# Routed rows that carry their shares, and routed results added to layer 1's tokens by accumulating DMAs

**Trace summary.** One profiled execution on the slowest core, in us unless ns is written; L12 is line 12 of the kernel. 1 busy time (PEld: TensorE's weight loads), 2 busy tenths in 40 slices (PEclk: granted clock), 3 DMA queues, 4 the chain that ended last, 5 costly groups with the idle time before them and its releaser, 6 DMA issues.

```text
span 1578.3 us, 25639 instructions
## 1 busy us (share of the span) xinstructions
PE 1078.2 (68%) x8813; PEld 721.5 (46%) x8813; DVE 964.2 (61%) x2140; ACT 720.2 (46%) x1204; POOL 454.6 (29%) x444
## 2 busy tenths in 40 slices
PE   3766667766642799999204547586887778787875
PEld 1444434544321699899101214353545445454454
DVE  4574464665556477877615557577767767767433
ACT  2332232333343577777101336364646555655552
POOL 1134644653566000000564252406051510000000
PEclk9788878788766899999655659798988979888787
DMA  7513513321222798987534142414142321111100
GB/s 287 193 51 146 187 67 120 133 81 40 81 93 93 235 334 299 313 301 264 177 100 110 51 129 65 128 45 123 39 117 69 112 79 43 42 42 33 42 22 14
DMA packets 108140, 193.42 MB, mean 123 GB/s; under 512 B 21488, under 2 KB 46704, under 8 KB 107504
## 3 DMA queue, kind: packets, MB, share of 16 engines
q1 hardware_dynamic: 89584, 141.44, 27.0%
q0 software_dynamic: 18432, 50.36, 9.9%
HBM read 98.66 MB, written 79.95 MB: 113 GB/s over the span
## 4 chain that ended last, share of the span: by engine, by line
PE 21%; DVE 16%; issue 5%; another core or an unknown queue 4%; ACT 2%; DVEq 2%; DMA 1%; SPq 1%; ACTq 0%
PE bank L357 11%; DVE row_max L1753 5%; PE bank L1561 4%; PE bank L1517 3%; DVE x_tok L1707 3%; DVE spikes L1813 2%; PE bank L1477 2%; DVEq L1705 1%; PE bank L1500 1%; DVE mixed L1771 1%; DVE hid_lo L1804 1%; PE bank L383 1%; DVE spikes L1810 1%; DVE stats L1693 1%
## 5 line engine op out<-in xcount | busy, mean ns | idle before, releaser
L1753 DVE TENSOR_REDUCE row_max<-bank 128x2 f32<-128x512 f32 x256 | 164.9, 684 | 134.2 <-PE bank L1477 82.6
L1026 POOL DMA_INDIRECT xs<-w_hi,slot_row x192 | 196.7, 1024 | 117.6 <-DVE slot_row L906 62.1
L1856 POOL DMA_INDIRECT y_in<-ys,y_row x168 | 172.5, 1027 | 188.5 <-DVE x_tok L1707 141.1
L1625 ACT ACTIVATE prob<-bank 128x512 f32<-128x512 f32 x256 | 138.3, 589 | 90.5 <-PE bank L1500 58.4
L357 PE MATMUL bank<-xf_hi,w_hi 128*128 128x256 f16 (+1 forms) x320 | 114.3, 357 | 36.3 <-DVE xf_lo L1798 28.0
L1477 PE MATMUL bank<-k_stack,q_stack 48*128 48x256 f16 x512 | 58.4, 311 | 100.5 <-DVE row_max L1753 78.7
L357 PE MATMUL bank<-xf_hi,w_lo 128*128 128x256 f16 (+1 forms) x320 | 114.3, 357 | 2.3 <-issue 1.5
L357 PE MATMUL bank<-xf_lo,w_hi 128*128 128x256 f16 (+1 forms) x320 | 115.0, 359 | 1.1 <-issue 1.1
L1866 POOL TENSOR_TENSOR rstd_f<-var_eps_f,minus_half 128x2 f32<-128x2 f32 x16 | 15.0, 937 | 345.8 <-DVE var_eps_f L1698 345.7
L1883 POOL DMA_INDIRECT y_in<-ys,y_row x24 | 23.3, 972 | 256.4 <-issue 256.4
L357 PE MATMUL bank<-xt_tile,w_routed 128*128 128x256 f16 x768 | 95.2, 274 | 0.0
(11 more groups left out here) (214 smaller groups left out, 2799.8 us busy)
## 6 DMA issues: line engine op xcount, KB each, us to landing
row_tile<-xs SPq DMA_DIRECT2D x128, 256.0 KB, 3.6
ys<-y_tile SPq DMA_DIRECT2D x128, 256.0 KB, 3.4
xs<-zeros SPq DMA_DIRECT2D x32, 256.0 KB, 4.6
w_routed<-in_weights_r SPq DMA_DIRECT2D x4, 2048.0 KB
inverse<-den_mid SPq DMA_DIRECT2D x64, 128.0 KB
ctx_t<-in_ctx SPq DMA_DIRECT2D x8, 512.0 KB
ct_mid<-ct SPq DMA_DIRECT2D x8, 512.0 KB
ct<-ct_mid SPq DMA_DIRECT2D x8, 512.0 KB
```

The source lines that it names most:

```text
L1026: nc.gpsimd.indirect_dma_start(xs[:, :], bass.IndirectOffsetOnAxis(slot_row[p][:, tt, k:k + 1], axis=0), x_row[g % 3][:, tt, :, :].rearran ...
L1625: nc.scalar.activation(prob[:, h % NPR, :, :], seconds.bank((n, h))[:, :], ACT.Exp, scale=float(HD) ** -0.5).then_inc(seconds.reader((n, h ...
L1753: V.tensor_reduce(row_max[n % PAIR][:, :, m, j], firsts.bank((n, 2 * j + m))[:, :].rearrange("p (q k) -> p q k", q=2), AX_X, ALU.max).then ...
L1856: nc.gpsimd.indirect_dma_start(y_in[:, k, tt, :], None, ys[:, :], bass.IndirectOffsetOnAxis(y_row[:, g * TT + tt, k:k + 1], axis=0)) \
```

**Starting point.**

| | before |
|---|---|
| median of three executions | 1583.79 us (1582.92 to 1583.98) |
| the profiled execution | 1580.07 us |
| its span | 1578.3 us |
| its mean granted clock of PE | 0.815 |
| PE busy | 1078.2 us, 68% |
| DVE busy | 964.2 us, 61% |
| ACT busy | 720.2 us, 46% |
| POOL busy | 454.6 us, 29% |
| instructions | 25639 |

**Computes.**

```python
x = x + tanh(g_xattn[0]) * retention(layernorm(x), ctx)        # xPos, decay mask
n = layernorm(x)
topk_idx, topk_w = router(n)          # 32 experts in 8 groups, 6 of the best 4 groups
topk_w = 2.5 * topk_w / (topk_w.sum(-1) + 1e-20)
combine = zeros(T, 32).at[rows, topk_idx].add(topk_w)
h = relu(einsum('th,eih->tei', n, up_w)) ** 2 * combine[:, :, None]
moe_out = einsum('tei,ehi->th', h, down_w)
shared = relu(n @ shared_up.T) ** 2 @ shared_down.T
x = x + tanh(g_ffn[0]) * (moe_out + shared)
x = x + tanh(g_xattn[1]) * attention16(layernorm(x), ctx)      # 16 heads of 16
x = x + tanh(g_ffn[1]) * spikes(layernorm(x)) / 5              # 5 steps
```

**Change tried.** It touches all three blocks.

- A routed row becomes 288 float32 places: the 512 float16 values in the first 256, and behind them the token's 32 expert shares (`x_share`). `xs`, `zeros`, the row tiles and the transfers grow with it.
- `weigh` writes `combine` straight into `x_share` and no longer picks six shares; it moves from slot 97 to 87, and the first `send` of a group waits for it (`weighed`).
- The table of the tiles has a third column, the expert's number. POOL copies, per pair, the share of the tile's expert out of the loaded rows into `row_share`; SP waits for that copy before it loads the buffer again, and the two evictions wait for it. Each eviction becomes two of 128x256 with a share per partition as scale.
- In layer 1 `add_routed` is no longer DVE's. POOL issues 24 indirect DMAs per group that add the rows of `ys` into `x_tok`. The first on a 128-token tile waits for the load of `x_tok`, every other for the one before on the same tile. Those of group g+1 stand at slots 13 to 30.25 of turn g, behind `power_x`. `moments_x` waits for them all. `y_in` and `share` are gone.
- The start of layer 1 fills `k_stack` with three whole memsets, and PE waits for the presets only ahead of its first mix.

The diff, cut to its core:

```diff
@@ -48,6 +48,7 @@
+ROW_COLS = D + EXPERTS
@@ -277,10 +277,10 @@
-        tab = sb("tab", [P, 2], to=layer0)
-        tab_row = sb("tab_row", [1, 2, TILES], I32, layer0)
+        tab = sb("tab", [P, 3], to=layer0)
+        tab_row = sb("tab_row", [1, 3, TILES], I32, layer0)
...
-        zeros = sb("zeros", [P, TILE * 2 * D // P], F16, layer0)
+        zeros = sb("zeros", [P, TILE * ROW_COLS // P], to=layer0)
@@ -400,8 +400,14 @@
-            x_row = [w1_hi[:, n * 2 * TT * D:(n + 1) * 2 * TT * D].rearrange("p (t n d) -> p t n d", t=TT, n=2)
-                     for n in range(3)]
+            x_rows = [w1_hi[:, n * 2 * TT * ROW_COLS:(n + 1) * 2 * TT * ROW_COLS].bitcast(F32) for n in range(2)] \
+                + [sb("x_rows2", [P, TT * ROW_COLS], to=first)[:, :]]
+            x_whole = [r.rearrange("p (t c) -> p t c", t=TT) for r in x_rows]
+            x_row = [r.bitcast(F16).rearrange("p (t c) -> p t c", t=TT)[:, :, 0:2 * D]
+                     .rearrange("p t (n d) -> p t n d", n=2) for r in x_rows]
+            x_share = [r[:, :, D:] for r in x_whole]
@@ -434,7 +438,7 @@
-            RANK_AT, SLOT_AT, WEIGH_AT, SEND_AT, X_OUT_AT = 88, 91, 97, 93, 99
+            RANK_AT, SLOT_AT, WEIGH_AT, SEND_AT, X_OUT_AT = 88, 91, 87, 93, 99
@@ -914,15 +918,8 @@
-                    V.tensor_tensor(combine[:, :, :], chosen[:, :, :],
-                                    total[:, :].unsqueeze(2).to_broadcast([P, TT, EXPERTS]), ALU.mult)
-                    done(V.tensor_tensor(picked[:, :, :, :],
-                                         slot[:, :, :].unsqueeze(2).to_broadcast([P, TT, TOP_K, EXPERTS]),
-                                         slot8[:, :, 0:TOP_K].unsqueeze(3).to_broadcast([P, TT, TOP_K, EXPERTS]),
-                                         ALU.is_equal))
-                    done(V.tensor_tensor(picked[:, :, :, :], picked[:, :, :, :],
-                                         combine[:, :, :].unsqueeze(2).to_broadcast([P, TT, TOP_K, EXPERTS]), ALU.mult))
-                    done(V.tensor_reduce(share[:, tts, :], picked[:, :, :, :], AX_X, ALU.add))
+                    V.tensor_tensor(x_share[g % 3], chosen[:, :, :],
+                                    total[:, :].unsqueeze(2).to_broadcast([P, TT, EXPERTS]), ALU.mult).then_inc(weighed.sem, 1)
@@ -988,6 +985,7 @@
+                    V.tensor_scalar(tab[:, 2:3], whose[:, :], float(EXPERTS - 1), None, ALU.min)
@@ -1022,9 +1020,10 @@
                         pool.wait_ge(row_low.sem, row_low.at(g, 0))
+                        pool.wait_ge(weighed.sem, weighed.at(g, 0))
                         pool.wait_ge(slotted.sem, slotted.at(g, 0))
                     nc.gpsimd.indirect_dma_start(xs[:, :], bass.IndirectOffsetOnAxis(slot_row[p][:, tt, k:k + 1], axis=0),
-                                                 x_row[g % 3][:, tt, :, :].rearrange("p n d -> p (n d)"), None) \
+                                                 x_whole[g % 3][:, tt, :], None) \
                       .then_inc(sent[g % 3], 16)
@@ -1046,7 +1045,9 @@
-            rows = [sb(f"row_tile{b}", [P, 2, 2, 2 * D], F16, second) for b in range(NR)]
+            rows = [sb(f"row_tile{b}", [P, 2, 2, ROW_COLS], to=second) for b in range(NR)]
+            NS = 6
+            row_share = sb("row_share", [P, NS, 2, 2], to=second)
@@ -1095,6 +1097,7 @@
                         wait(sp, rows_full[1], n - NR + 1)
+                        wait(sp, shared_out, n - NR + 1)
                         for j in range(2):
@@ -1191,8 +1194,11 @@
                         wait(act, stored[tile % NO], 16 * (tile // NO))
-                        nc.scalar.activation(y[:, tile % NO, :, :].rearrange("p h d -> p (h d)"), y_bank[tile % NY][:, :],
-                                             ACT.Copy).then_inc(y_done[0], 1)
+                        act.wait_ge(shared_out, tile // 2 + 1)
+                        for h in range(2):
+                            ins = nc.scalar.activation(y[:, tile % NO, h, :], y_bank[tile % NY][:, h * D:(h + 1) * D], ACT.Copy,
+                                                       scale=row_share[:, tile // 2 % NS, 0, h:h + 1])
+                        ins.then_inc(y_done[0], 1)
                     if n % 8 == 1 and n // 8 < PIECES1:
@@ -1243,8 +1249,11 @@
-                        V.tensor_copy(y[:, tile % NO, :, :].rearrange("p h d -> p (h d)"), y_bank[tile % NY][:, :]) \
-                         .then_inc(y_done[1], 1)
+                        dve.wait_ge(shared_out, tile // 2 + 1)
+                        for h in range(2):
+                            ins = V.tensor_scalar(y[:, tile % NO, h, :], y_bank[tile % NY][:, h * D:(h + 1) * D],
+                                                  row_share[:, tile // 2 % NS, 1, h:h + 1], None, ALU.mult)
+                        ins.then_inc(y_done[1], 1)
@@ -1254,6 +1263,22 @@
+            @block.gpsimd
+            def _(pool):
+                sets = [[pool.alloc_register(f"expert{n}_{i}") for i in range(BATCH_TILES)] for n in range(2)]
+                pool.wait_ge(tab_in, 1)
+                expert_of = []
+                for n in range(PAIRS):
+                    if 2 * n % BATCH_TILES == 0:
+                        expert_of += entries(pool, 2, 2 * n // BATCH_TILES, sets, EXPERTS - 1)
+                    pool.wait_ge(rows_loaded[n % NR], 32 * (n // NR + 1))
+                    for j in range(2):
+                        wait(pool, y_done[j], n - NS + 1)
+                    for j in range(2):
+                        ins = nc.gpsimd.tensor_copy(row_share[:, n % NS, j, :].unsqueeze(2),
+                                                    rows[n % NR][:, j, :, bass.ds(expert_of[2 * n + j] + D, 1)])
+                    ins.then_inc(shared_out, 1)
@@ -1300,8 +1324,8 @@
-            MOE_AT = (0, 2, 4, 6, 8, 10)
...
+            GATHER_AT = NORM_X + 2
@@ -1506,6 +1529,8 @@
+                    if (n, i) == (0, 0):
+                        pe.wait_ge(preset, 2)
@@ -1577,7 +1602,6 @@
-                pe.wait_ge(preset, 2)
@@ -1697,20 +1721,9 @@
-                def add_routed(k):
-                    dve.wait_ge(y_got[k], 16 * TT * (g + 1))
-                    if k == 0:
-                        dve.wait_ge(x_in[g % NXT], 16 * (g // NXT + 1))
-                    dve.drain()
-                    for tt in range(TT):
-                        ins = V.scalar_tensor_tensor(out=x_tok[g % NXT][:, tt, :], in0=y_in[:, k, tt, :],
-                                                     scalar=share[:, g * TT + tt, k:k + 1], in1=x_tok[g % NXT][:, tt, :],
-                                                     op0=ALU.mult, op1=ALU.add)
-                    ins.then_inc(moe.sem, 1)
                 def moments_x():
-                    dve.wait_ge(moe.sem, moe.at(g, TOP_K - 1))
+                    for s in y_added:
+                        dve.wait_ge(s, 16 * TOP_K * (g + 1))
                     if g > 0:
@@ -1820,8 +1833,7 @@
-                steps = ([(MOE_AT[k], add_routed, k) for k in range(TOP_K)]
-                         + [(NORM_X, moments_x), (NORM_X + 4, shift_x)]
+                steps = ([(NORM_X, moments_x), (NORM_X + 4, shift_x)]
@@ -1839,23 +1851,24 @@
-                    for m in range(2):
-                        ins = V.memset(t[64 * m + 32:64 * m + 64, :, :], SM)
+                    ins = V.memset(t[:, :, :], SM)
...
+            def add_routed(pool, g, k, tt):
+                if k == 0:
+                    pool.wait_ge(x_in[g % NXT], 16 * (g // NXT + 1))
+                else:
+                    pool.wait_ge(y_added[tt], 16 * (TOP_K * g + k))
+                nc.gpsimd.indirect_dma_start(x_tok[g % NXT][:, tt, :], None, ys[:, :],
+                                             bass.IndirectOffsetOnAxis(y_row[:, g * TT + tt, k:k + 1], axis=0),
+                                             compute_op=ALU.add).then_inc(y_added[tt], 16)
...
-                def gather(g, k, tt):
-                    if tt == 0:
-                        wait(pool, moe.sem, moe.at(g - 1, k))
-                    nc.gpsimd.indirect_dma_start(y_in[:, k, tt, :], None, ys[:, :],
-                                                 bass.IndirectOffsetOnAxis(y_row[:, g * TT + tt, k:k + 1], axis=0)) \
-                      .then_inc(y_got[k], 16)
@@ -1868,7 +1881,8 @@
-                    steps += [(MOE_AT[k] + 1 + tt / TT, gather, g + 1, k, tt) for k in range(TOP_K) for tt in range(TT)]
+                    steps += [(GATHER_AT + 3 * k + .75 * tt, add_routed, pool, g + 1, k, tt)
+                              for k in range(TOP_K) for tt in range(TT)]
@@ -1880,9 +1894,7 @@
-                        nc.gpsimd.indirect_dma_start(y_in[:, k, tt, :], None, ys[:, :],
-                                                     bass.IndirectOffsetOnAxis(y_row[:, tt, k:k + 1], axis=0)) \
-                          .then_inc(y_got[k], 16)
+                        add_routed(pool, 0, k, tt)
@@ -1942,7 +1954,7 @@
```

(2 more changed lines are left out.)

18 lines of the change are left out of this document (7 added, 11 removed).

**Predicted.** PE was taken to bound the routed tiles, hand-overs layer 1's steady turns, with PE waiting for DVE in layer 0. Terms +2.9 − 21 + 1.4 + 3 − 16 − 7.5 − 27 = −64 gave 1516, plus 3.7: 1520 us, range 1476 to 1570.

**Effect.** The edit saved 2.8% of the run time.

The changed kernel takes 1533.97 us (median of four runs, 1532.56 to 1535.53) against 1583.36 for the kernel before (median of four, 1568.95 to 1583.98): a ratio of 0.9718 by the record of all runs (0.9688 of the two medians), interval 0.967 to 0.9766. It is faster, as forecast, but by 49 us where 64 were forecast; 1533.97 lies inside the range. The profiled execution is the one of 1532.56 us, span 1530.8.

What follows compares the result with a forecast made beforehand.

Steps and rivals of the forecast that it cites:

- Zeros: Layer 0: longer zero stores take SP's queue 26.5 us instead of 23.55 and delay ACT's load; +2.9 us.
- Weigh: Layer 0: three operations dropped, six moved ahead of the ranks; −21 us over seven groups, +1.4 in the last.
- Routed tiles: Tiles: PE stays the bound; halved evictions cost ACT 0.59 us more a pair, slips make +3 us.
- Start of layer 1: Group 0's accumulating gathers in six rounds of 5.1 us, first power_x at 805 instead of 821.17; −16 us.
- Turn 1: Layer 1: group 2's gathers now stand behind the power instead of ahead of it; −7.5 us.
- The adds: Layer 1: DVE's adds, 41 us of the chain over six turns, vanish; two thirds gained, −27 us.
- Stalls: Waits for an "unknown queue", 68 us of the chain, stay since there are as many gathers; 0, bounds −40 to +30.
- Later turns: Layer 1: 16 gathers ahead of the first power_f on POOL are covered unless a round exceeds 8 us; 0.
- Slow rounds: Rival, layer 1: accumulating rounds last beyond 9.6 us, so the kernel is slower, 1597 us at 10; chance 0.14.
- The stalls go with the bursts: Rival: links space the gathers, so 40 of the 68 us of unknown waits go; 1480 us; chance 0.17.
- The adds are replaced: Rival, layer 1: other hand-overs as long replace DVE's adds, the turn stays at 86 us; 1547 us; chance 0.21.
- It doesn't do what it says: Rival: gathers still come in one burst behind power_x, weigh only changes places on PE's path; 1541 us; chance 0.05.

Runs made afterwards that it cites:

- moved: The kernel before with only its gathers, still plain and added on DVE, moved behind power_x of the turn before; 1627.34 us, ratio 1.0285.
- narrow: The kernel after with routed rows of 256 float32 places again, shares left out, so routed results differ from the reference; 1537.71 us, ratio 0.9718.
- noadd: The kernel after with plain gathers in place of accumulating ones, same waits and places, so the sum is left out; 1617.99 us, ratio 1.0225.
- before_copy2: The kernel before with two small POOL copies behind each layer 0 scatter (not the last group's) and each gather of layer 1's turns; 1527.3 us, 0.9643.
- copy2: The kernel after, complete, with two small POOL copies behind each layer 0 scatter except in the last group; 1473.77 us, ratio 0.9304.
- paced: noadd with two small POOL copies behind each layer 0 scatter and each plain gather; 1465.5 us, ratio 0.9301.

**Why the prediction was right or wrong.**

**Zeros: right.** SP's queue took 26.06 us (26.5 forecast) and ACT's load came 2.1 us later than before (47.32 to 49.43); 2.9 forecast.

**Weigh: wrong, the step that failed.** The wait it went by did vanish: 44.3 us of PE's waiting for w_hi came down to 3.8. But the layer lost. The prediction took the stretch behind the ranks for the one that sets the turn ("behind L925 everything is 4.82 earlier"), because PE waited there: the 4.82 brought nothing, while the 1.72 "ahead of it" was paid in full. That shows in the kernels without copies. There POOL stands idle ahead of a group's second power and waits for DVE's var_eps; in six of the eight groups the six kept operations now stand ahead of that on DVE. A timeline of one turn before (POOL alone)

```profile
269.14 1.04 POOL L1009 TENSOR_TENSOR rstd<-var_eps,minus_half 128x4 f32<-128x4 f32 x1 [4.61 <-DVE var_eps L765]
```

and of one turn of the kernel after (DVE and POOL):

```profile
273.70 0.28 DVE L915 SCALAR_TENSOR_TENSOR chosen<-e_out,score 128x128 f32<-128x128 f32 x1
...
278.21 0.17 DVE L769 TENSOR_SCALAR var_eps<-moments 128x4 f32<-128x4 f32 x1
...
278.46 1.03 POOL L1007 TENSOR_TENSOR rstd<-var_eps,minus_half 128x4 f32<-128x4 f32 x1 [5.99 <-DVE var_eps L769]
```

From the start of POOL's last step on rot_k to that power are 5.57 to 5.94 us in these groups before, and 7.29 to 7.65 after: 9.9 us in all six. moved, with the old weigh, shows the times of before, narrow and noadd, with the new one, those of after. So 9.9 of the measured 17.3 are the six operations, near the prediction's bound of +12 ("all six on the path, nothing gained"), and some 2 are the zeros; the other 5 lie within the 14 by which equal code differed, and that they belong to the change is not shown. With copies (before_copy2 to copy2) the layer loses 7.6, zeros included, in place of −21 + 1.4 + 2.9: there POOL no longer waits ahead of its second power, and the turn runs over slot_row, the scatters and the next power. The three dropped operations stood behind slot_row, beside that loop; that the later slot_row is due to the six kept ones, which now stand ahead of it, is argued from their order on DVE. That the added wait for weighed costs nothing was right at slot 87: the sends wait for slot_row.

**Routed tiles: right, with one size off.** +1.5 for +3, less than the 4 by which equal code differs (243.3 after, 247.3 noadd), and PE at 157.05 of 160. A half takes ScalarE 475 ns and VectorE 478, in the groups of the window from 580 to 740 of the kernel after (count, busy us, mean ns):

```profile
L1254 DVE TENSOR_SCALAR y_tile<-bank,row_share 128x256 f32<-128x256 f32 x88 | 38.3, 478 | 0.0
L1199 ACT ACTIVATE y_tile<-bank,row_share 128x256 f32<-128x256 f32 x90 | 37.7, 475 | 0.0
```

I had taken 588, from an SBUF source. The Trainium skill's 172 cycles and one per element (VectorE: DVE Perf Modes, "The TRN2 errata") gave an estimate of 0.36; the row lies between the two. narrow, with the halves and without the bytes, took the time of before.

**Start of layer 1: right sign, mis-sized.** −7.2 (54.0 into the layer instead of 61.2) for −16. The failed term is the round: 4 × 1.28 = 5.1 took a plain gather's issue for that of an accumulating one, which is 1.85, so a round is 7.4, and six rounds are 13.8 us longer than forecast. 5.4 us for x_tok's load (778.81 to 784.21), 42.6 for the issues, 3.9 to the reader and 2.2 for the moments make 54.0. The moments, for which 5.9 stood in the sum, gave 3.7 of it back. What an accumulate costs lies in POOL's issue; from the last issue to the reader were 3.87 us (826.77 to 830.64), 3.44 for a plain one. The estimate of 6.9 from the Trainium skill's two source reads (Collectives: The Full Stack, "The bandwidth ceiling: the fold count and why AG ≠ RS ≠ AR") is not borne out: the landing did not double. That 6.9 lies nearer to the measured round of 7.4 than 5.1 does is luck, since the round is POOL's issue.

**Turn 1: right, in part by luck.** 49.9 us from power_x to power_x instead of 55.6: −5.8 for −7.5. The wait behind group 2's gathers is gone, as forecast. But the turn is now POOL's, where 24 issues of 1.85 are 44; with the prediction's rounds it would not have been, so the size is in part luck.

**The adds: right in sign, the size open. Stalls: wrong.** Steady turns came to 76 us, not to 80 to 82. With plain gathers behind power_x, leaving the adds out takes layer 1 from 862.2 (moved) to 826.0 (noadd). These 36 us lie within the forecast's 14 to 41, but they are one execution of each, with late time of 210 and 193, and the two also differ in what a gather waits for. The other parts, against before: the place costs 43.9 (moved), the place without the adds and with plain gathers still costs 7.7 (noadd), spacing in the old place gives 6.4 (before_copy2). Place, no adds and spacing together give 66 to 77 (after 752.0, paced 741.7). So together the steps are worth more than the sum of their parts, and the forecast priced them apart, with the stalls at 0. What failed there is the count: the number of gathers stayed, and the 68 us of "unknown queue" in the chain went. It went in the runs where POOL issues them further apart. At 1.25 apart, with work beside them, plain gathers bring late waits; the accumulating ones, slower to issue, bring none. And the earlier trace rows holds layer 1 alone: the 165 us of late time in layer 0 stood in no term. How much of the steady turn's fall from 84 (before_copy2) to 76 (paced) is the adds and how much the place wasn't tried.

**Later turns: right, but for one.** The round of 7.4 stays under the 8 that were free: power_f runs 28.2 us after power_x (1084.08 to 1112.28), 25.1 before. In five turns it does stand behind the gathers on POOL, for 1.8 to 3.5 us in four of them, and there shift_f still comes 4.0 to 5.5 us after it. In the first of them it stood 11.8 us, and shift_f followed at once, so this one was not covered.

**The rivals.** Slow rounds did not come: 7.4, not 9.6. The stalls go with the bursts came true in layer 1, where all 121 us of late time went, but by the issue's length and not, as it said, by links that wait: POOL never waited for one. The adds are replaced did not come: the turn did not stay at 86. It doesn't do what it says came true for weigh, and for the one burst behind power_x as well (24 issues in 42.5 to 45.3 us, without a wait for a landing), but the turn fell all the same. That the total lies in the range is luck in part: an unpriced gain in layer 1 (15.8 more than forecast) stood against a lost term in layer 0 (34.0).
